# Layer 1's xk doubled by one float32r pass over its rounded and low parts

**Trace summary.** The page is one execution under the profiler, slowest core; times in us unless marked ns, Lnnn a source line. Parts: engine busy times, 40 slices in busy tenths (PEclk is TensorE's granted clock), DMA queues, the critical chain, the costliest instruction groups (busy, mean ns, idle before and its releaser), DMA issues.

```text
span 2568.2 us, 31923 instructions
## 1 busy us (share of the span) xinstructions
PE 2464.2 (96%) x8896; PEld 1603.3 (62%) x8896; DVE 2233.3 (87%) x2009; ACT 1294.4 (50%) x1504; POOL 2137.2 (83%) x1303
## 2 busy tenths in 40 slices
PE   0799999999999999999999999999999999999998
PEld 0466666666666666666666666666666666666665
DVE  1799898998889988899898889889899898989986
ACT  1454544554555555555545455545555545445543
POOL 6899898888889888898888889888898888887654
PEclk9999999999999999999999999999999999999999
DMA  4645554644645545654544645535555545645532
GB/s 97 252 163 214 201 207 155 214 183 163 227 167 188 217 148 199 229 182 163 215 182 177 229 154 192 225 131 217 212 177 184 195 181 200 226 147 201 223 118 76
DMA packets 119864, 477.24 MB, mean 186 GB/s; under 512 B 22981, under 2 KB 55254, under 8 KB 79515
## 3 DMA queue, kind: packets, MB, share of 16 engines
q1 hardware_dynamic: 90640, 466.58, 48.4%
q0 software_dynamic: 19968, 5.15, 2.1%
q10 hardware_dynamic: 9163, 4.64, 0.7%
HBM read 468.49 MB, written 7.74 MB: 185 GB/s over the span
## 4 chain that ended last, share of the span: by engine, by line
POOL 55%; PE 22%; issue 21%; DVE 1%; DMA 1%; ACT 0%; POOLq 0%; DVEq 0%; SPq 0%; ACTq 0%
POOL product_lo L439 38%; POOL gathered_x L431 17%; PE z_bank L867 8%; PE z_bank L843 4%; PE z_bank L880 4%; PE z_bank L882 4%; PE xk L835 1%; DVE products L730 1%; PE side L899 0%; DMA x_stack<-x0t_scratch 0%; PE side L907 0%; POOL ids_now L426 0%; DMA ids_all<-in_ids 0%; ACT product_hi L576 0%; PE side L829 0%
## 5 line engine op out<-in xcount | busy, mean ns | idle before, releaser
L439 POOL TENSOR_TENSOR product_lo<-products,product_hi 128x1024 fp32r<-128x1024 f32 (+1 forms) x640 | 1522.3, 2397 | 265.3 <-ACT product_hi L576 256.1
L730 DVE TENSOR_TENSOR products<-xk,x_bcast 128x1024 f32<-128x1024 f32 x1024 | 1210.7, 1212 | 104.1 <-issue 44.8
L576 ACT CAST product_hi<-products 128x1024 fp32r<-128x1024 f32 (+1 forms) x640 | 671.9, 1050 | 846.3 <-DVE products L730 804.9
L867 PE MATMUL z_bank<-products,w_whole 128*128 128x512 f32 (+1 forms) x2176 | 1025.1, 593 | 3.0 <-DVE products L730 3.0
L880 PE MATMUL z_bank<-product_hi,w_hi 128*128 128x512 f32 (+1 forms) x1920 | 852.9, 454 | 31.0 <-ACT product_hi L576 29.4
L843 PE MATMUL z_bank<-product_lo,w_hi 128*128 128x512 f32 (+1 forms) x1920 | 728.0, 460 | 4.2 <-POOL product_lo L439 4.2
L431 POOL DMA_INDIRECT gathered_x<-in_tbl,ids_now x624 | 609.0, 976 | 143.9 <-issue 131.5
L882 PE MATMUL z_bank<-product_hi,w_lo 128*128 128x512 f32 (+1 forms) x1792 | 704.5, 393 | 0.0
L867 PEld LDWEIGHTS z_bank<-products,w_whole 128*128 128x128 f32 (+1 forms) x2176 | 408.0, 189 | 308.1 <-issue 260.7
L843 PEld LDWEIGHTS z_bank<-product_lo,w_hi 128*128 128x128 f32 (+1 forms) x1920 | 360.0, 189 | 218.3 <-issue 139.5
L880 PEld LDWEIGHTS z_bank<-product_hi,w_hi 128*128 128x128 f32 (+1 forms) x1920 | 361.6, 188 | 186.2 <-issue 79.4
(11 more groups left out here) (35 smaller groups left out, 557.5 us busy)
## 6 DMA issues: line engine op xcount, KB each, us to landing
x_bcast<-x0t_scratch SPq DMA_DIRECT2D x256, 1024.0 KB, 6.0
x_pair<-x0t_scratch SPq DMA_DIRECT2D x64, 1638.0 KB
x_bcast<-x0t_scratch SPq DMA_DIRECT2D x64, 768.0 KB, 4.7
x_bcast<-x0t_scratch SPq DMA_DIRECT2D x64, 256.0 KB, 4.6
x_stack<-x0t_scratch SPq DMA_DIRECT2D x64, 234.0 KB
gathered_x<-in_tbl,ids_now POOLq DMA_INDIRECT x624, 3.3
x0t_scratch<-x0t SPq DMA_DIRECT2D x16, 256.0 KB
x0t_scratch<-x0t SPq DMA_DIRECT2D x16, 160.0 KB
```

Of the source, the lines that this page charges most:

```text
L439: nc.gpsimd.tensor_tensor(product_lo[0:r, at, 0:group.n, :], product_of(i, group, group.c, group.n), product_hi[0:r, at, 0:group.n, :].bit ...
L576: nc.scalar.copy(product_hi[0:r, at, 0:group.n, :], product_of(i, group, group.c, group.n))\
L730: last = nc.vector.tensor_tensor(product_of(i, group, c, n), a.unsqueeze(1).broadcast_to([r, n, COLS]), b, ALU.mult)
L867: last = nc.tensor.matmul(z_now, w_whole[0:r, place[which, c], :], product_of(i, group, c, 1)[:, 0, :], start=(c == 0), stop=(ends and lat ...
```

**Old kernel.**

| | us |
|---|---|
| median of 3 runs | 2579.4 |
| lowest, highest | 2570.33, 2580.42 |
| profiled execution, its own time | 2570.21 |
| its span | 2568.2 |
| PE busy | 2464.2 (96%) |
| DVE busy | 2233.3 (87%) |
| POOL busy | 2137.2 (83%) |
| ACT busy | 1294.4 (50%) |

**Task.**

```
e = stack([tbl_f[ids[:, f]] for f in range(39)], axis=1)       # 2048 x 39 x 16
x0 = xk = e
for idx, (W, b) in enumerate(three layers of 128 maps):
    z = relu(einsum('bhd,bkd,hks->bsd', x0, xk, W) + b)
    if idx != 2:
        xk = z[:, :64, :]; direct.append(z[:, 64:, :])
    else:
        direct.append(z)
logit = sum(concatenate(direct, axis=1), axis=-1)              # 2048 x 256
h = relu(concatenate([logit, dense_ctx], axis=1) @ W_top1 + b_top1)
h = relu(h @ W_top2 + b_top2)
y = h @ W_top3
```

**Modification.** For layer 1's xk, ScalarE makes two activations instead of one: the first writes the relu rounded to float32r to partitions 0 to 63 of `xk_parts`, the second writes the full float32 relu to partitions 0 to 63 of the PSUM bank `xk1`. VectorE subtracts the one from the other in front of layer 2's seventh group, and its result, the low part, goes to partitions 64 to 127 of `xk_parts`. TensorE then makes one float32r matmul of `xk_parts` with a matrix that adds the two halves and doubles the rows, behind the fourth group of layer 2 instead of the third. Layer 2's xk is fed as before. The new matrix is loaded and rounded once at the start.

```diff
+XK_LOW_AT = 6
...
+        xk_parts = sb("xk_parts", [P, COLS], fp32r)
+        twice_parts = sb("twice_parts", [P, P], fp32r)
...
+            sp.dma_start(logit_10[:], t["twice_parts"]).then_inc(twice_loaded, 16)
...
                 act.wait_ge(product_used, contracted)
-                nc.scalar.activation(xk_once[HALF:P, :], z_of(q)[0:HALF, :], ACT.Relu,
+                if layer == 0:
+                    nc.scalar.activation(xk_parts[0:HALF, :], z_of(q)[0:HALF, :], ACT.Relu,
+                                         bias=bias[layer][0:HALF, :])
+                to = xk[1][0:HALF, :] if layer == 0 else xk_once[HALF:P, :]
+                nc.scalar.activation(to, z_of(q)[0:HALF, :], ACT.Relu,
                                      bias=bias[layer][0:HALF, :]).then_inc(xk_once_ready[layer + 1], 1)
...
+            dve.wait_ge(twice_loaded, 16 * 2)
+            nc.vector.tensor_copy(twice_parts[:], logit_10[:])
...
+            def xk_low_part(layer, tile):
+
+                dve.wait_ge(xk_once_ready[layer], tile + 1)
+                nc.vector.tensor_tensor(xk_parts[HALF:P, :], xk[layer][0:HALF, :],
+                                        xk_parts[0:HALF, :].bitcast(fp32), ALU.subtract)\
+                    .then_inc(xk1_parts_ready, 1)
+
-            def make(i, layer, tile=None):
+            def make(i, layer, tile=None, next_tile=None):
...
                 for group in layer:
+                    if next_tile is not None and group.g == XK_LOW_AT:
+                        xk_low_part(1, next_tile)
...
             make(None, START[0])
+            xk_low_part(1, 0)
...
-                    make(i, second_layer)
+                    make(i, second_layer, None, tile + 1 if next_zeroth else None)
...
-                pe.wait_ge(xk_once_ready[layer], tile + 1)
-                nc.tensor.matmul(xk[layer][:, :], twice[:, :], xk_once[:, :], start=True, stop=True)\
-                    .then_inc(xk_ready[layer], 1)
+                if layer == 1:
+                    pe.wait_ge(xk1_parts_ready, tile + 1)
+                    last = nc.tensor.matmul(xk[1][:, :], twice_parts[:, :], xk_parts[:, :], start=True, stop=True)
+                else:
+                    pe.wait_ge(xk_once_ready[2], tile + 1)
+                    last = nc.tensor.matmul(xk[2][:, :], twice[:, :], xk_once[:, :], start=True, stop=True)
+                last.then_inc(xk_ready[layer], 1)
...
-                        contract(i, second_layer, tile, q, 2, 1, tile + 1)
+                        contract(i, second_layer, tile, q, 3, 1, tile + 1)
...
+    give("twice_parts", np.repeat(np.tile(np.eye(HALF, dtype=np.float32), (2, 1)), 2, axis=1))
```

More of the change, by code:

```diff
@@ L323, in build @@
         xk_once_ready = [None, sem("xk1_once_ready"), sem("xk2_once_ready")]
+        xk1_parts_ready = sem("xk1_parts_ready")
         xk_ready = [None, sem("xk1_ready"), sem("xk2_ready")]
@@ L922, in _ @@
             pe.wait_ge(w_twin_loaded, 16 * 2)
-            pe.wait_ge(twice_loaded, 16)
+            pe.wait_ge(twice_loaded, 16 * 2)
             pe.wait_ge(zeroed, 1)
```

**Outcome.** The kernel now needs 2.7% less time.

| | us |
|---|---|
| before, median of 4 runs | 2576.91 (2570.33 to 2580.42) |
| after, median of 4 runs | 2505.6 (2502.06 to 2510.43) |
| ratio | 0.9727, 95% interval 0.97 to 0.9755 |
| span of the profiled run, before and after | 2568.2, 2500.2 |

The account below looks back on a forecast made before the run. The prediction took TensorE, busy for 96% of the span, as the bound: 40 us saved by the pass, less 17 at the loop turns and 1 at the start, gives 22 us less: 2558 us, range 2540 to 2574.

Parts of the forecast that it names:

- The shorter pass, 40 us: Layer 1's doubling on TensorE: one float32r pass for a float32 matmul saves 0.63 us, 64 times: 40 us.
- The added work is free inside a tile: ScalarE's second activation (0.68 us) and VectorE's subtraction (about 0.6) stay off the path; low part at 1039.9, wanted at 1042.1.
- the feared slower kernel: VectorE's lead is thinner, it paces layers 2 and 1 in every tile: 64 times 0.6 us added, 2618 us; slower 0.05.
- The start, 1 us: At the kernel's start, the change gives back about 1 us.
- The loop turns, 17 us back: At 14 loop turns, VectorE ends layer 2 later and TensorE earlier; TensorE's wait grows about 1.25 us each: 17 us.

**Why the prediction was wrong.**

The main cause of the miss: almost half of the gain has nothing to do with the work that was changed. The kernel before lost time at each of the 13 turns of its hardware loop, because VectorE stood still for about 1.6 and 3.4 us (means of the 13) while its instructions were loaded. The change adds six VectorE instructions ahead of the loop, and at its new place the loop turns without these loads. Six one-element memsets ahead of the loop of the old kernel, and nothing else, took it from 2575.6 to 2543.0 us, 32.6 less.

**The shorter pass, 40 us: right.** The prediction took 0.63 us off each of 64 doublings on the engine that bounds the kernel. The doubling falls from 0.86 to 0.24 us on TensorE, and the time falls with it. With the gaps away, this pass over the rounded part alone took the kernel from 2543.0 to 2506.2 us, 36.8 less, in spite of a start 4 us later.

**The added work is free inside a tile: right, with less room than forecast.** The prediction had the low part ready 2.2 us before TensorE wants it, read from the first of a block's four tiles. In the kernel after it is ready 2.7 us ahead in that tile, but only 1.05, 0.55 and 0.46 us ahead in the other three. TensorE still never waits for it in the loop. The kernel with all of the change took 2505.6 us; the one with six memsets ahead of the loop and the rounded part's pass, but neither the second activation nor the subtraction, 2506.2. So the feared slower kernel, in which VectorE sets the pace and adds 0.6 us 64 times, did not come.

**The start, 1 us: too small.** The first doubling now comes at 87.2 us instead of 83.4. Of these 3.8 us, 1.6 are there already at VectorE's first products (74.4 instead of 72.8 us), for a reason that no run isolates; the other 2.2 come where a second activation, a subtraction and the hand-over between three engines stand in front of the doubling. A pass that is 0.6 us shorter leaves about 3 us.

**The loop turns, 17 us back: wrong, and this is the step that failed.** The prediction said that VectorE stands still for 1.38 and 3.19 us at each of 14 turns, kept these gaps for the new kernel, and let TensorE's wait behind them grow by 1.25 us a turn. In place of 17 us lost, the turns gave 33 back, 2.5 at each of 13. The prediction took a gap that ended on "issue", so on nothing that the profile shows, for a fixed cost of a loop turn. It was a load of instructions: with the gaps, a queue that loads instructions moved 80 packets; without them, 15, in every kernel run. And in all four kernels with gaps, each of the two gaps ends at all 13 turns about 2 us after the start of such a packet: 2.1 to 2.3 us for the first, 1.9 to 2.1 for the second. A program that changes this engine's number of instructions ahead of the loop may end such a gap or bring it. Where the gaps stay, a growth as such was a fair estimate: with only the shorter pass and the loop in its old place, the saving was 25.3 us, not 36.8, so the waits grew by about 11.5 us, or 0.9 a turn, against 0.63 counted for TensorE's earlier arrival.

The Trainium skill has the mechanism: "Runtime: NRT & Kernel Launch", section "Instruction fetch mechanics", says that most engines hold two blocks of 256 instructions, and TensorE more, and that a taken branch to a block that isn't held must wait for its load. By this, a loop of 266 to 270 instructions fits when it lies in two blocks, and is loaded anew each time round when it touches three. The traces agree that the jump back is followed by loads for which VectorE waits, and that gaps hang on the loop's place: none with the loop behind 195 instructions (266 or 270 long), gaps at 189 (266 and 270 long) and at 187 (270 long). They don't show the size of a block. Counted from the program's first instruction, a loop behind 189 would end at 455 or 459, inside the page's first two blocks; for gaps here and none at 195, some 61 to 66 further instructions would have to stand ahead of the program's own (an estimate from the page's 256), and no run shows them. The packets, too, are of about 8 KiB (0.66 MB in 80), where the page has blocks of 16 KiB. What the runs show is that six instructions more or less decide.

Summed: 40 for the pass (64 x 0.63, from the traces), 33 for the gaps as measured, 3 back at the start, which is 70 of the 71 us.

What stays open is the price of a gap. The loop of the new kernel was moved by letting ScalarE make some of VectorE's weight copies. With the loop eight instructions earlier, the second gap stood behind the second product and the kernel took 2511.3 us; with it six earlier, where the old loop began, 2528.3 us; with eight tiny instructions in the place of the copies, so that it stood where the change puts it, 2503.5. Expected were 48 and 50 us, measured 8 and 25. VectorE's idle time in both gaps of the 13 turns adds up to 65 us in the kernel before, 40 with the loop six earlier and 26 with it eight earlier, for losses of 33, 25 and 8 us: less idle time, less loss, but not in proportion. In the one profiled execution of each moved kernel the gaps are long at the same three turns, the first, second and fifth, and shorter at the other ten, and no run here tells why.

**What to carry to other kernels.**

Idle time that ends on "issue" once in each turn of a hardware loop, together with packets on an instruction queue in proportion to the turns, is a load of instructions. In this case it belonged to the place of that engine's loop in its instruction stream, not to its work; the loop's length was not varied by itself. Look at it before a change is priced: shift the loop with a few idle instructions ahead and see whether the gaps go. A change that adds or removes instructions on that engine ahead of the loop can win or lose as much by this as by what it is for; here it was 33 of 71 us. A gap that the view puts down to another engine can be such a load too: compare its end with the times of the packets.

**What the runs showed of the hardware.**

- Six one-element memsets ahead of VectorE's loop of 266 instructions ended gaps of 1.2 to 2.8 and 3.2 to 3.8 us at each of 13 turns, cut the instruction queue's packets from 80 to 15, and the time by 32.6 us.
- In the four kernels with gaps, the first gap of a turn ended 2.1 to 2.3 us and the second 1.9 to 2.1 us after a packet of the instruction queue started, 13 times each; five such packets, most of them of 8 KiB, were moved for each turn.
- The same kernel with its loop begun behind 189 and behind 187 instructions instead of 195 lost 25 and 8 us. The second gap stood behind the first product (1.9 to 3.2 us) and behind the second (0.9 to 2.1 us).
- A float32r matmul of 128x512 took 0.23 to 0.24 us from start to start, a float32 one 0.86.
